# A metaformer block on eight cores: the depthwise convolution in window order, v split between three PSUM banks

## The edit

The pixels of a unit lie in window order from the start (window, row, column), and the shifted matmuls take a block of rows and columns out of each of the 8 windows. Bank 0 is taken out of PSUM with one copy of all 128 rows, q and 32 channels of v together, and bank 1 likewise. The last 32 channels of v are made by twelve steps, each for four pairs of windows; a pair goes to one group of 32 columns of TensorE and so to 32 rows of the bank, with 128 pixels. That bank then leaves with one ScalarE copy of 128x128. The two VectorE additions and the sort on GpSimd are gone. To turn v, TensorE transposes the two sets of 32 channels for each pair of windows and the last set with one transpose of 128x128: nine transposes, before four. Two of the three moves into xr take pieces of 56 pixels out of each window.

```diff
-            def evacuate(u, j, dst, sq_half, name, sq_name, sum_name):
-                nc.scalar.activation(placed(dst[:, u % 2, :]), by_place(conv_ps[j][0:C, :]), ACT.Copy,
-                                     scale=unscale[0:C, j:j + 1]).then_inc(done[name], 1)
+            def evacuate(u, j, dst, name, sq_name, sum_name):
+                nc.scalar.activation(dst[:, u % XB, :], conv_ps[j][:, :], ACT.Copy,
+                                     scale=unscale[:, j:j + 1]).then_inc(done[name], 1)
                 after(act, sum_name, u - 1)
-                nc.scalar.activation(placed(qk_sq[:, sq_half, :]), by_place(conv_ps[j][0:C, :]), ACT.Square,
+                nc.scalar.activation(qk_sq[:, j, :], conv_ps[j][0:C, :], ACT.Square,
                                      scale=unscale[0:C, j:j + 1]).then_inc(done[sq_name], 1)
-            def evacuate_v(u, j):
-                nc.scalar.activation(v_sb[j * PC:(j + 1) * PC, u % XB, :], conv_ps[j][C:C + PC, :], ACT.Copy,
-                                     scale=unscale[C:C + PC, j:j + 1]).then_inc(done[f"v{j}"], 1)
+            def evacuate_v2(c):
+                after(act, "cvc", c)
+                nc.scalar.activation(v2_sb[:, c % XB, :], conv_ps[2][:, 0:2 * NP], ACT.Copy,
+                                     scale=unscale[:, 2:3]).then_inc(done["v2"], 1)
...
                 for dy in STEPS:
                     r0, r1 = max(0, -dy), WS - max(0, dy)
-                    sp.dma_start(xr[(dy + 1) * E:(dy + 2) * E, side, r0 * ROW:r1 * ROW],
-                                 xa[2 * E:C, side, (r0 + dy) * ROW:(r1 + dy) * ROW]).then_inc(s_thirds[side], 16)
+                    sp.dma_start(per_window(xr[(dy + 1) * E:(dy + 2) * E, side, :])[:, :, r0 * WS:r1 * WS],
+                                 per_window(xa[2 * E:C, side, :])[:, :, (r0 + dy) * WS:(r1 + dy) * WS])\
+                      .then_inc(s_thirds[side], 16)
...
-            def last_of_v(c, i):
-                v2 = v_sb[2 * PC:C, c % XB, :].rearrange("p (r m) -> p r m", m=ROW)
...
-                nc.vector.scalar_tensor_tensor(
-                    v2[:, :, dst], conv_ps[2][p0:p0 + PC, :].rearrange("p (r m) -> p r m", m=ROW)[:, :, src],
-                    unscale[p0:p0 + PC, 2:3], v2[:, :, dst], ALU.mult, ALU.add).then_inc(done["v2s"], 1)
...
-            def order_v(s):
...
-                nc.gpsimd.tensor_scalar(placed(v_win[:, :]), by_place(v_sb[:, s % XB, :]),
-                                        1.0, 0.0, ALU.mult, ALU.add).then_inc(done["v_win"], 1)
...
+        def grid(ap):
+            return ap.rearrange("p (w r c) -> p w r c", r=WS, c=WS)
...
-                    def grid(ap, dr, dc):
-                        rows = ap.rearrange("p (r m) -> p r m", m=ROW)
-                        return rows[:, r0 + dr:r1 + dr, (c0 + dc) * NW:(c1 + dc) * NW]
-                    dst = grid(conv_ps[j][:, :], 0, 0)
+                    dst = grid(conv_ps[j][:, :])[:, :, r0:r1, c0:c1]
                     def shifted(x):
-                        return grid(x[:, c % 2, :], dy, dx)
+                        return grid(x[:, c % 2, :])[:, :, r0 + dy:r1 + dy, c0 + dx:c1 + dx]
...
             def conv2(c):
-                last_tile = slice(3 * WIDE, DY)
-                for dy in STEPS:
-                    r0, r1 = max(0, -dy), WS - max(0, dy)
-                    dst = conv_ps[2][0:3 * PC, r0 * ROW:r1 * ROW]
-                    for w, x in ((conv_a, xa), (conv_b, xb)):
-                        mm(dst, w[:, dy + 1, last_tile], x[:, c % 2, (r0 + dy) * ROW:(r1 + dy) * ROW],
-                           start=(dy == 0 and x is xa), stop=False)
-                mm(conv_ps[2][0:3 * PC, :], conv_r[:, last_tile], xr[:, c % 2, :], start=False, stop=True)\
-                  .then_inc(done["cvc"], 1)
+                for k in range(12):
+                    dy, dx = (STEPS[k // 3], STEPS[k % 3]) if k < 9 else (0, STEPS[k - 9])
+                    r0, r1, c0, c1 = max(0, -dy), WS - max(0, dy), max(0, -dx), WS - max(0, dx)
+                    cols = slice(3 * WIDE + (dx + 1) * PC, 3 * WIDE + (dx + 2) * PC)
+                    if k < 9:
+                        both = ((conv_a[:, dy + 1, cols], xa), (conv_b[:, dy + 1, cols], xb))
+                    else:
+                        both = ((conv_r[:, cols], xr),)
+                    for w, x in both:
+                        for i in range(NW // 2):
+                            pair = x[:, c % 2, i * 2 * NP:(i + 1) * 2 * NP]
+                            last = mm(grid(conv_ps[2][i * PC:(i + 1) * PC, 0:2 * NP])[:, :, r0:r1, c0:c1], w,
+                                      grid(pair)[:, :, r0 + dy:r1 + dy, c0 + dx:c1 + dx],
+                                      start=(k == 0 and x is xa), stop=(k == 11))
+                last.then_inc(done["cvc"], 1)
...
             def turn_v(s):
...
-                after(pe, "v_win", s)
-                to_pixels(turn_ps[:, 0, :], v_win).then_inc(done["vps"], 1)
+                after(pe, "qv", s)
+                after(pe, "kv", s)
+                after(pe, "v2", s)
+                turned = turn_ps[:, 0, 0:NQ * C].rearrange("p (i c) -> p i c", c=C)
+                for i in range(NW // 2):
+                    for j, src in enumerate((qv_sb, kv_sb)):
+                        nc.tensor.transpose(turned[:, i, j * PC:(j + 1) * PC],
+                                            src[C:C + PC, s % XB, i * 2 * NP:(i + 1) * 2 * NP],
+                                            ident[C:C + PC, C:C + PC])
+                nc.tensor.transpose(turned[:, :, 2 * PC:C], v2_sb[:, s % XB, :], ident).then_inc(done["vps"], 1)
```

More of the change, by code:

```diff
@@ L118, in metaformer_block_kernel @@
         xr = sb("xr", [KR, 2, PX], FP16)
[L119 to L122, removed]
+        qv_sb = sb("qv_sb", [C + PC, XB, PX])
+        kv_sb = sb("kv_sb", [C + PC, XB, PX])
+        v2_sb = sb("v2_sb", [NW // 2 * PC, XB, 2 * NP])
         qk_sq = sb("qk_sq", [C, 2, PX])
@@ L175, in metaformer_block_kernel @@
         s_kx = [sem(f"s_kx{i}") for i in range(2)]
-        names = ("cva cvb cvc q_sb k_sb v0 v1 v2a v2s v_win qsq ksq qss kss qkcl qkln qky qkta qktb qkr qn kn "
+        names = ("cva cvb cvc qv kv v2 qsq ksq qss kss qkcl qkln qky qkta qktb qkr qn kn "
                  "tq tk qT kT sp p_sp z_sp rz_sp gps g_ch gm_ch gs_ch "
@@ L446, in _ @@
                     after(act, "cvb", n)
-                    evacuate(n, 1, k_sb, 1, "k_sb", "ksq", "kss")
-                    evacuate_v(n, 1)
+                    evacuate(n, 1, kv_sb, "kv", "ksq", "kss")
                 if live(c):
-                    after(act, "cvc", c)
-                    nc.scalar.activation(v_sb[2 * PC:C, c % XB, :], conv_ps[2][PC:2 * PC, :],
-                                         ACT.Copy, scale=unscale[PC:2 * PC, 2:3]).then_inc(done["v2a"], 1)
+                    evacuate_v2(c)
+                if live(n):
+                    guess_norms(n)
                 if live(m):
                     weighted_v(m)
-                if live(n):
-                    guess_norms(n)
                 if live(s):
@@ L483, in _ @@
                     after(act, "cva", c)
-                    evacuate(c, 0, q_sb, 0, "q_sb", "qsq", "qss")
+                    evacuate(c, 0, qv_sb, "qv", "qsq", "qss")
                 if live(g):
@@ L488, in _ @@
                     guess(b)
-                if live(c):
-                    evacuate_v(c, 0)
             for t in LAST_SLOTS:
@@ L548, in _ @@
             nc.vector.tensor_copy(unscale[:, 1:2], row_scale[:, 1:2])
-            for p0 in range(0, 3 * PC, PC):
+            for p0 in range(0, NW // 2 * PC, PC):
                 nc.vector.tensor_copy(unscale[p0:p0 + PC, 2:3], row_scale[0:PC, 2:3])
@@ L615, in unit_norm @@
             def unit_norm(n, j, dst, src, name):
-                nc.vector.tensor_tensor(per_window(dst), per_window(src[:, n % 2, :]),
+                nc.vector.tensor_tensor(per_window(dst), per_window(src[0:C, n % XB, :]),
                                         qk_r[:, j, :].unsqueeze(2).to_broadcast([C, NW, NP]),
@@ L662, in setup_between @@
                     for side in range(2):
-                        last = nc.vector.tensor_copy(by_place(xr[3 * E:KR, side, :]),
-                                                     edge_rows.unsqueeze(2).to_broadcast([KR - 3 * E, NP, NW]))
+                        last = nc.vector.tensor_copy(per_window(xr[3 * E:KR, side, :]),
+                                                     edge_rows.unsqueeze(1).to_broadcast([KR - 3 * E, NW, NP]))
                     last.then_inc(s_edge, 1)
@@ L732, in norm_q @@
                 after(dve, "qkr", n)
-                unit_norm(n, 0, qn[:, n % 2, :], q_sb, "qn")
+                unit_norm(n, 0, qn[:, n % 2, :], qv_sb, "qn")
             def norm_k(n):
@@ L738, in norm_k @@
                 parted(dve, n - 1)
-                unit_norm(n, 1, kn[:, :], k_sb, "kn")
+                unit_norm(n, 1, kn[:, :], kv_sb, "kn")
             def shift_scores(s):
@@ L823, in _ @@
```

(28 more changed lines are left out.)

## The computation

```python
xw = windows(_ln_c(x))                                 # (4096, 96, 8, 8), layer norm over channels
qkv = jnp.einsum('oi,bihw->bohw', qkv_w, xw) + qkv_b[None, :, None, None]
qkv = jax.lax.conv_general_dilated(qkv, dw_w, (1, 1), 'SAME',
                                   feature_group_count=3 * C) + dw_b[None, :, None, None]
q, k, v = jnp.split(qkv, 3, axis=1)                    # 96 channels each, 6 heads of 16
q = normalised(q * scale); k = normalised(k)           # each channel over its 64 pixels
attn_ch = softmax(jnp.einsum('bhcn,bhdn->bhcd', q, k) * temperature)
attn_sp = softmax(jnp.einsum('bhcn,bhcm->bhnm', q, k) + bias)
out = jnp.einsum('bhcd,bhdn->bhcn', attn_ch, v)
out = jnp.einsum('bhcn,bhnm->bhcm', out, attn_sp)
x = x + proj(out)                                      # 96 x 96, with a bias
t = _to_tokens(x)
x = t + ffn(_ln_t(t))                                  # 96 -> 384 -> 96, operands in eight bits
```

## Where the time went without the edit

| | before |
|---|---|
| median of 3 runs | 1413.84 us (1409.95 to 1414.23) |
| profiled execution, its own time | 1412.08 us |
| its span on the slowest core | 1410.5 us |
| busy: PE, PEld, DVE, ACT, POOL | 87%, 54%, 76%, 71%, 25% |
| granted TensorE clock, eight cores | 0.966 to 0.978 of full speed |
| ACT: copy of k (L357), copy of q (L357), square (L360), mean of one | 1.158 us, 1.137 us, 1.121 us |
| ACT: copy of 32 channels of v (L365 twice a unit, L451 once), mean of one | 0.68 us |
| ACT: plain copy of 96x512 float32 out of PSUM (L376, L403), mean of one | 0.59 us |
| DVE: add of an outer block to v (L705), twice a unit, mean of one | 0.68 us |
| POOL: v into window order (L943), once a unit, mean of one | 1.08 us |

### Profiler output for the unedited kernel

How to read it: one execution, slowest core, us unless ns; L and a number is a source line. 1 busy time by engine, 2 the same in 40 slices (tenths; PEclk the granted TensorE clock), 3 DMA queues, 4 the chain that set the end, 5 groups by cost and what they waited for, 6 DMA issues and landing times.

```text
span 1410.5 us, 54576 instructions; the slowest of 8 cores (1395.3 to 1410.5 us)
## 1 busy us (share of the span) xinstructions
PE 1220.9 (87%) x20742; PEld 757.5 (54%) x20742; DVE 1068.6 (76%) x3145; ACT 999.6 (71%) x1615; POOL 356.0 (25%) x650
## 2 busy tenths in 40 slices
PE   0188999999998998999999999999999999999974
PEld 0045565556555555655555556555555555555542
DVE  1456788878788788778888888878887888788652
ACT  0155777777778777868777777777877887788644
POOL 1111222322232133123312332233223321332121
PEclk9999999999999999999999999999999999999965
DMA  1211111121112111111211121111211121111100
GB/s 56 79 38 43 52 45 50 50 54 45 47 51 56 41 49 52 45 51 46 55 45 50 50 54 50 49 47 53 57 44 48 49 57 44 47 44 45 35 25 18
DMA packets 96405, 67.42 MB, mean 48 GB/s; under 512 B 64721, under 2 KB 83377, under 8 KB 96049
## 3 DMA queue, kind: packets, MB, share of 16 engines
q1 hardware_dynamic: 95906, 63.37, 17.4%
q10 hardware_dynamic: 240, 0.57, 0.1%
HBM read 27.25 MB, written 12.58 MB: 28 GB/s over the span
## 4 chain that ended last, share of the span: by engine, by line
PE 55%; ACT 14%; issue 12%; DVE 12%; DMA 4%; SPq 2%; DVEq 0%; ACTq 0%; POOLq 0%
PE conv_ps L1007 9%; PE conv_ps L1008 8%; PE wide_ps L1043 5%; PE wide_ps L1099 5%; PE conv_ps L1034 4%; PE conv_ps L1127 4%; DVE z_sp L783 4%; ACT v_sb L365 4%; PE wide_ps L1054 4%; PE conv_ps L1010 4%; DMA dw_all<-dw_taps 3%; PE wide_ps L1119 3%; ACT qk_sq L360 3%; DVE hb L777 2%; PE conv_ps L1021 2%
## 5 line engine op out<-in xcount | busy, mean ns | idle before, releaser
L1007 PE MATMUL conv_ps<-xa,conv_a 128*128 128x448 f16 (+2 forms) x1152 | 402.9, 350 | 7.3 <-DVE xb L858 1.8
L1008 PE MATMUL conv_ps<-xb,conv_b 128*128 128x448 f16 (+2 forms) x1152 | 401.6, 349 | 1.0 <-issue 1.0
L951 POOL TENSOR_TENSOR o_sb<-x,fb 96x512 f32<-96x512 f32 x64 | 73.6, 1151 | 850.3 <-DVE fb L819 850.3
L370 ACT ACTIVATE p_sp<-wide_ps 128x512 f32<-128x512 f32 x192 | 100.9, 599 | 134.7 <-PE wide_ps L1043 134.7
L1007 PEld LDWEIGHTS conv_ps<-xa,conv_a 128*128 128x128 f16 x1152 | 112.6, 98 | 112.2 <-issue 49.1
L414 ACT ACTIVATE h<-wide_ps 128x1536 f16<-128x1536 f32 x64 | 92.9, 1451 | 80.4 <-PE wide_ps L1119 80.4
L1008 PEld LDWEIGHTS conv_ps<-xb,conv_b 128*128 128x128 f16 x1152 | 113.4, 98 | 64.2 <-issue 3.3
L360 ACT ACTIVATE qk_sq<-conv_ps,unscale 96x512 f32<-96x512 f32 x128 | 143.5, 1121 | 0.0
L934 POOL TENSOR_SCALAR xn<-x_pix,ln_r,ln_nb 128x96 f32<-128x96 f32 x256 | 104.2, 421 | 108.8 <-DVE ln_nb L586 108.8
L934 POOL TENSOR_SCALAR xn<-xp,ln_r,ln_nb 128x96 f32<-128x96 f32 x256 | 107.7, 435 | 91.3 <-DVE ln_nb L586 91.3
L770 DVE SCALAR_TENSOR_TENSOR x<-conv_ps,mats,xc 96x512 f32<-96x512 f32 x64 | 47.8, 746 | 95.1 <-PE conv_ps L1127 95.1
(11 more groups left out here) (117 smaller groups left out, 2547.1 us busy)
## 6 DMA issues: line engine op xcount, KB each, us to landing
xp<-x_pix SPq DMA_DIRECT2D x64, 192.0 KB, 3.6
kx<-kn SPq DMA_DIRECT2D x384, 32.0 KB, 2.0
xc<-x_chan SPq DMA_DIRECT2D x64, 192.0 KB, 2.6
out<-o_sb SPq DMA_DIRECT2D x64, 192.0 KB, 2.6
xr<-xa SPq DMA_DIRECT2D x128, 28.0 KB, 1.8
xa<-xa SPq DMA_DIRECT2D x64, 32.0 KB, 1.8
xb<-xa SPq DMA_DIRECT2D x64, 32.0 KB, 1.9
xr<-xa SPq DMA_DIRECT2D x64, 32.0 KB, 1.9
```

What stands on the lines that cost most here:

```text
L370: nc.scalar.activation(p_sp[:, s % 2, r, :, :, :].rearrange("p w a n -> p (w a n)"), wide_ps[:, r, :], ACT.Exp).then_inc(done["p_sp"], 1)
L1007: mm(dst, conv_a[:, dy + 1, cols(dx)], shifted(xa), start=(k == 0), stop=False)
L1008: mm(dst, conv_b[:, dy + 1, cols(dx)], shifted(xb), start=False, stop=False)
```

## Timing with the edit

The kernel now needs 2.8% more time.

The change made the kernel slower: 1.0277 times the time before, 95% interval 1.024 to 1.0315. In three of the five runs one die or the other ran at a lower clock, and those are left out; the other two took 1454.24 and 1454.81 us, against 1414.23 us before, so about 40 us more.

What follows compares the result with a forecast made beforehand. TensorE's stream was taken as the bound: 18.5 us plus 0.2 and 0.4 makes 19.1, plus 1.5 of pauses 20.6 us per slot, +0.6 over 64 units, about 38 us: 1450 us, 8 in 10 between 1370 and 1500.

Steps and rivals of the forecast that it cites:

- TensorE's own need: TensorE's stream per slot without waits or pauses: about 18.5 us before, 19.1 us after the change.
- what waits and pauses add: Per slot: mean about 20.0 us before; after, pauses in two slots of three cost 1.5 us, giving 20.6 us.
- the pauses: Small matmuls through weigh_v and channel_scores: run grows from 144 to 228 pairs; pauses at two slots in three cost 1.5 us.
- the step that failed: Matmuls of banks 0 and 1: taken to cost what they did; the forecast had no term for them.
- the 84 small matmuls themselves: Last 32 channels of v: 1.6 us in place of about 1.4 us for seven matmuls, so +0.2 us.
- ScalarE's wait: Ahead of the bias matmuls, TensorE waits 1.15 us per slot for ScalarE's u_sb; this should vanish.
- the turn of v: Transposes of v on TensorE: from four, 0.33 us, to nine, so +0.4 us.
- ScalarE's four passes over q and k: ScalarE's four permuted passes, 1.12 to 1.16 us each, become plain ones of about 0.6 us.

## Review

### Why the prediction was right in its sum and wrong in its terms

**The direction and the size held, by terms that partly offset each other.** I forecast 1450 us, 38 us slower; it took about 1454 us, 40 us slower. I put TensorE's own need (the slot if nothing ever held it up) at 18.5 us before and 19.1 after, and the mean slot at 20.0 and then 20.6. The traces give 18.08 and 19.24, and 20.13 and 20.93. So the growth of TensorE's work came out 0.56 us too small, and what waits and pauses add, which I left at 1.5 us, fell by 0.36 instead, from 2.05 to 1.69 us. That the sum came so close is in part luck.

**The main cause.** Before, ScalarE held TensorE up for 1.14 us in each slot (0.90 ahead of the bias matmuls and 0.24 ahead of bank 0). The change removed that, and gave TensorE 1.16 us more of its own work and 0.78 us more of pauses, most of them in its instruction supply: +0.80 us per slot, 41 us over 51 steady slots. The work is 0.71 us for rows of 7 pixels and 0.54 for nine transposes, less 0.1 for the last 32 channels of v. With the three things undone that the change put on TensorE, and ScalarE's relief kept, the kernel took 1351.57 us, 4.2% less than before. So the gain was there. It was more than paid back by three costs of 33 to 36 us each: rows of 7 pixels, nine transposes, and 84 small matmuls with the pauses that they bring.

**Left out: rows of 7 pixels (the step that failed).** I took the matmuls of banks 0 and 1 to cost what they did, as they have as many columns. In window order a sideways step leaves rows of 7 pixels, and each takes the time of 8: 392 columns start 0.19 us apart in place of 0.165. Over all of them that is 1664 columns' time per unit, 0.70 us. With flat runs of as many columns in their place the kernel took 1.0045 times the time before instead of 1.0277, about 33 us less. Put into the kernel before, rows of 7 made TensorE's own need 0.71 us longer there too. The Trainium skill, "SBUF — State Buffer", Door 1: The DMA port swizzle, in its note on cachelines, says that any non-contiguous PSUM access pattern significantly slows down matmuls. Here rows of 7 cost one part in seven, but runs of 56 pixels, which aren't contiguous either, cost nothing: in them 448 columns took 0.19 us, as in one run. Whether PSUM or the operand sets the time, no run here separates.

**Overestimated: the 84 small matmuls themselves.** I took 1.6 us for them, between weigh_v's 12 ns each and twice that, and 1.4 for the seven that they replaced. They took 1.21 us, 14 ns each. (From start to start weigh_v's 96 take 0.99 us, 10 ns each and not 12.) The first of them begins 0.10 us later than the columns ahead of it account for, so in all they cost 0.1 us less than the seven, and not 0.2 more. As seven matmuls of 128 rows in the kernel after, TensorE's own need was 0.09 us longer, so the four column groups are no cost by themselves. The Trainium skill, "TensorEngine Tiling (Array Packing)", Key Properties, says that different tiles can execute weight loads and matmuls in parallel; the trace agrees, as one set of four of these matmuls, 128 columns each and 512 in all, starts 0.07 us behind the other, where one matmul of 512 columns takes 0.22 us.

**Right in kind: the pauses.** I expected the longer run of small instructions, the 84 directly ahead of weigh_v and channel_scores, to bring pauses more often, and a cost of some 0.9 us per slot. With ScalarE's waits taken out, what holds TensorE up beyond its own need went from 0.91 to 1.69 us, so 0.78. Pauses of over 0.3 us inside the small-matmul loops rose from 21 to 59 per core, and 98% of them end 1.2 to 1.7 us after a 16 KB load of instructions has landed, where chance would give one in 14. Of 78 us a core (42 before), weigh_v has 20.2 (1.4 before) and channel_scores 42.0 (40.9). With the same bank made by seven matmuls these two had 9.6 us together, and the kernel took 1.0019 times the time before.

But another 15.4 us (0.1 before) lie in the spatial scores, the loop right behind the bias matmuls, where I expected none. They stay without the 84 matmuls (18.9 us). The kernel after and its four variants, all without ScalarE's wait ahead of the bias matmuls, have them, 14.5 us or more; the kernel before and its variant with rows of 7, both with that wait, don't (0.1 and 0.3 us). So part of the freed wait came back as pauses just behind the place where it had been.

The Trainium skill, "Runtime: NRT & Kernel Launch", Instruction fetch mechanics, says that instructions come in 16 KiB blocks and that the cost of crossing into the next is mostly hidden. The block size agrees. The cost isn't hidden in runs of small matmuls: up to 2.5 us at a time, and on the core with the longest span 66.2 of the 69.9 us that TensorE's matmuls wait on issue stand in those loops.

**Right: the turn of v.** I added 0.4 us for nine transposes; with four of them put back TensorE's own need was 0.55 us shorter, 0.45 in the turn and 0.09 in the stage ahead of it, and the kernel took 1.004 times the time before, about 33 us less.

**Right in kind: ScalarE's wait.** I said that the wait of 1.15 us ahead of the bias matmuls would vanish, and it did. That another 0.24 us stood ahead of bank 0 in nine slots of ten, too short for the list of waits, I hadn't seen; and in the slot that I read, the wait ahead of the bias matmuls was 1.31 us from start to start, of which the row shows 1.15 as idle. Together these made TensorE's own need before 0.4 us less than I took it to be. Where such waits stand, much of a longer TensorE stage is free: rows of 7 alone, put into the kernel before, made TensorE's own need 0.71 us longer and the slot 0.17, as 0.35 went into the two waits and 0.19 into fewer pauses. The kernel took 0.6% more (0.35 to 0.85); in the kernel after, rows of 7 cost 2.3%. ScalarE's four passes over q and k took 0.68 us each and not the 0.6 I counted; the wait went all the same.

### What to carry to other kernels

Work moved from a second engine onto the one that would be next to bound the slot has to be counted on that engine in full, run by run, before the relief is booked: here 1.14 us of wait were exchanged for 1.94 us of TensorE. Don't price a matmul by its column count alone when its pattern changes: compare start to start for the same column count in both layouts. Before a matmul is split into many small ones, look at what stands behind it: here 84 small ones ahead of 144 took the pauses in weigh_v and channel_scores to 62 us a core, and seven large ones in their place left 9.6. And a wait that is taken away can uncover the next limits: here pauses in the spatial scores and, with TensorE's added work undone, a wait for GpSimd.

### What the runs showed that I had not expected

- A row of 7 pixels, float16 in the operand and float32 in PSUM, takes TensorE the time of 8: 392 columns 0.19 us in place of 0.165, 448 columns 0.21 in place of 0.19. Runs of 56 pixels cost nothing.
- 84 matmuls of 128x32 on four column groups take 1.21 us, and with the 0.10 us ahead of the first of them 0.09 us less than seven of 128 rows and up to 512 columns.
- Behind the output layer, the first transpose that takes 32 rows begins 0.09 us later than one that takes 96.
- Pauses in the spatial scores came with the end of a wait that stood ahead of them: 0.1 us a core before, 14.5 to 19.1 us in every kernel without the wait.
- A wait of 0.24 us in nine slots of ten, 15 us in all, was all but absent from the list of waits (1.5 us); it showed as a distance between starts.
